# Rests of a bf16 split in a PSUM bank, and normalisations on ScalarE, in a two-layer attention, Mamba and mixture-of-experts kernel

## The edit

In the second layer, for batches 2 to 8: ScalarE copies dt * u to the bank `p_acc`; VectorE forms the rest there, in place, and reads it there again for the third part. Batch 1 keeps its rest in SBUF. So that the bank is free at that time, the shared expert's unit of batch b is done in the steps of batch b+1, its down matmul comes after the out-projection's (which now starts the accumulation), `result` moves from step 9 to step 12, and the first half of the out-projection waits for the third parts and moves from step 26 to 27. Batch 8's unit stays in batch 8. In the first layer, the layer norm and both normalisations for the second layer go from VectorE, which subtracted the mean and multiplied, to ScalarE, which applies scale and bias; VectorE makes the biases (minus mean times scale).

Core of the diff, with the semaphores' declarations and the calls of unchanged meaning left out:

```diff
...
         def root(b):
             pool.wait_ge(ln_var.sem, ln_var.at(b))
+            pool.wait_ge(ln_done.sem, ln_done.at(b - 1))
         def first_rest(b):
...
     def scalar(act):
-        start(act, [xt_copied, lat_copied, v_copied, sc_copied, exp_done, part1, part2, gated, xt2_copied, ht2_copied, eg_done])
+        start(act, [ln_done, pre_done, xt_copied, lat_copied, v_copied, sc_copied, exp_done, part1, part2, gated, xt2_copied, ht2_copied, eg_done])
+        def normalize(b):
+            act.wait_ge(ln_shift.sem, ln_shift.at(b))
+            act.wait_ge(xt_full.sem, xt_full.at(b - 1))
+            for t in range(TT):
+                ins = nc.scalar.activation(xn[:, t], x[:, -b % NX, t], ACT.Identity, bias=below[:, t:t + 1], scale=rstd[:, t:t + 1])
+            ins.then_inc(ln_done.sem, 1)
+
+        def pre_normalize(b):
+            act.wait_ge(pre_shift.sem, pre_shift.at(b, 2))
+            for t in range(TT):
+                ins = nc.scalar.activation(rows[:, TT * (b - 1) + t, 0:D], x1[:, b % 2, t], ACT.Identity, bias=below2[:, 0, t:t + 1],
+                                           scale=root2[:, 0, t:t + 1])
+            ins.then_inc(pre_done.sem, 1)
+            act.wait_ge(pre_shift.sem, pre_shift.at(b))
+            act.wait_ge(pre_full.sem, pre_full.at(b - 1, 2))
+            for t in range(TT):
+                ins = nc.scalar.activation(xnr[:, t], x1[:, b % 2, t], ACT.Identity, bias=below2[:, 1, t:t + 1], scale=rr[:, t:t + 1])
+            ins.then_inc(pre_done.sem, 1)
+
         def copy_xt(b):
...
                 if pre:
+                    pre_normalize(b - 2)
...
                 if b + 2 <= B:
+                    normalize(b + 2)
         def tail(k):
+            if k == 2:
+                pre_normalize(B)
...
             nc.vector.tensor_scalar(ve[:], mv[:, :, 1], EPS, None, ALU.add).then_inc(ln_var.sem, 1)
-        def normalize(b):
+        def shift_mean(b):
             dve.wait_ge(ln_rstd.sem, ln_rstd.at(b))
-            dve.wait_ge(xt_full.sem, xt_full.at(b - 1))
-            for t in range(TT):
-                ins = nc.vector.tensor_scalar(xn[:, t], x[:, -b % NX, t], mv[:, t, 0:1], rstd[:, t:t + 1], ALU.subtract, ALU.mult)
-            ins.then_inc(ln_done.sem, 1)
+            dve.wait_ge(ln_done.sem, ln_done.at(b - 1))
+            nc.vector.scalar_tensor_tensor(below[:], mv[:, :, 0], -1.0, rstd[:], ALU.mult, ALU.mult).then_inc(ln_shift.sem, 1)
         def rope_q(b):
...
             nc.vector.tensor_scalar(var2[:, 1], rr[:], EPS, None, ALU.add).then_inc(pre_stats.sem, 1)
-        def pre_normalize(b):
+        def pre_means(b):
             dve.wait_ge(pre_root.sem, pre_root.at(b))
-            nc.vector.tensor_tensor(rr[:], root2[:, 0], root2[:, 1], ALU.mult).then_inc(pre_done.sem, 1)
-            for t in range(TT):
-                ins = nc.vector.tensor_scalar(rows[:, TT * (b - 1) + t, 0:D], x1[:, b % 2, t], mv2[:, t, 0:1], root2[:, 0, t:t + 1],
-                                              ALU.subtract, ALU.mult)
-            ins.then_inc(pre_done.sem, 1)
-            dve.wait_ge(pre_done.sem, pre_done.at(b, 1))
-            dve.wait_ge(pre_full.sem, pre_full.at(b - 1, 2))
-            for t in range(TT):
-                ins = nc.vector.tensor_scalar(xnr[:, t], x1[:, b % 2, t], mv2[:, t, 0:1], rr[:, t:t + 1], ALU.subtract, ALU.mult)
-            ins.then_inc(pre_done.sem, 1)
+            nc.vector.tensor_tensor(rr[:], root2[:, 0], root2[:, 1], ALU.mult).then_inc(pre_shift.sem, 1)
+            dve.wait_ge(pre_done.sem, pre_done.at(b - 1))
+            nc.vector.scalar_tensor_tensor(below2[:, 0], mv2[:, :, 0], -1.0, root2[:, 0], ALU.mult, ALU.mult).then_inc(pre_shift.sem, 1)
+            dve.wait_ge(pre_shift.sem, pre_shift.at(b, 1))
+            nc.vector.scalar_tensor_tensor(below2[:, 1], mv2[:, :, 0], -1.0, rr[:], ALU.mult, ALU.mult).then_inc(pre_shift.sem, 1)
         def choose(grp):
...
                 if pre:
-                    pre_normalize(b - 2)
+                    pre_means(b - 2)
...
                 if b + 2 <= B:
-                    normalize(b + 2)
+                    shift_mean(b + 2)
...
         def pre_turn(b, i):
-            pe.wait_ge(pre_done.sem, pre_done.at(b, i + 2))
+            pe.wait_ge(pre_done.sem, pre_done.at(b, i + 1))
...
     for b in range(1, B + 1):
-        for m in range(1 + PAIRS):
-            pair = PAIRS * (b - 1) + m - 1 if m else None
-            if pair is None or pair < 2 * NPAIR:
-                plan.append((GROUPS * (b - 1) + GATE[m], b, pair, len(plan) + 1))
+        if b > 1:
+            plan.append((GROUPS * (b - 1) + GATE[0], b - 1, None, len(plan) + 1))
+        for m in range(PAIRS):
+            pair = PAIRS * (b - 1) + m
+            if pair < 2 * NPAIR:
+                plan.append((GROUPS * (b - 1) + GATE[m + 1], b, pair, len(plan) + 1))
+        if b == B:
+            plan.append((GROUPS * (b - 1) + GATE[2], b, None, len(plan) + 1))
...
             bring[place] = (*pairs[n // TT], n % TT)
+
+    def rest_of(b, s):
+        return rest[:, s] if b == 1 else p_acc
     def start(eng, mine):
...
                         load_ht(b + 2)
-                    if k == 12:
-                        load_xt(b + 2)
                 if nxt:
+                    if b > 1 and k == 12:
+                        load_xt(b + 1)
...
             nc.scalar.activation(part[:, s, 0], dtu[:, 1, s], ACT.Copy).then_inc(part1.sem, 1)
+        def copy_product(b, s):
+            if s:
+                act.wait_ge(part3.sem, part3.at(b, 1))
+            else:
+                act.wait_ge(res_done.sem, res_done.at(b - 2))
+            nc.scalar.activation(p_acc, dtu[:, 1, s], ACT.Copy).then_inc(product_copied.sem, 1)
+
         def second_part(b, s):
             act.wait_ge(rest1.sem, rest1.at(b, s + 1))
-            nc.scalar.activation(part[:, s, 1], rest[:, s], ACT.Copy).then_inc(part2.sem, 1)
+            nc.scalar.activation(part[:, s, 1], rest_of(b, s), ACT.Copy).then_inc(part2.sem, 1)
         def decay(b, k):
...
                     first_part(b + 1, (k - 19) // 4)
+                    copy_product(b + 1, (k - 19) // 4)
         def main(tail):
             act.wait_ge(before["x1"].sem, before["x1"].at(B))
+            act.sem_inc(product_copied.sem, ST)
...
         def second_rest(b, s):
             dve.wait_ge(part1.sem, part1.at(b, s + 1))
-            dve.wait_ge(dt_step.sem, dt_step.at(b, 2 * s + 2))
-            nc.vector.tensor_tensor(rest[:, s], dtu[:, 1, s], part[:, s, 0], ALU.subtract).then_inc(rest1.sem, 1)
+            if b == 1:
+                dve.wait_ge(dt_step.sem, dt_step.at(b, 2 * s + 2))
+                whole = dtu[:, 1, s]
+            else:
+                dve.wait_ge(product_copied.sem, product_copied.at(b, s + 1))
+                whole = p_acc
+            nc.vector.tensor_tensor(rest_of(b, s), whole, part[:, s, 0], ALU.subtract).then_inc(rest1.sem, 1)
         def third_part(b, s):
             dve.wait_ge(rest1.sem, rest1.at(b, s + 1))
-            nc.vector.tensor_tensor(part[:, s, 2], rest[:, s], part[:, s, 1], ALU.subtract).then_inc(part3.sem, 1)
+            nc.vector.tensor_tensor(part[:, s, 2], rest_of(b, s), part[:, s, 1], ALU.subtract).then_inc(part3.sem, 1)
         def inject(b, p, k):
...
         def result(b):
             dve.wait_ge(acc_full.sem, acc_full.at(b))
+            if b < B:
+                dve.wait_ge(down_done.sem, down_done.at(shared_unit[b]))
...
                     gate_last(q)
-                if old and k == (11 if b == B else 9):
+                if old and k == (12 if b <= B else 9):
...
             if j is None:
-                if t == 0:
+                if t == 0 and b == B:
                     ins = nc.tensor.matmul(p_acc[:, bass.ts(i, D)], sg[:, t, bass.ts(i, 128)],
-                                           shared[:, 2 * FF1 + 128 * t:2 * FF1 + 128 * t + 128], start=(t == 0 and i == 0), stop=False)
+                                           shared[:, 2 * FF1 + 128 * t:2 * FF1 + 128 * t + 128],
+                                           start=(b == B and t == 0 and i == 0), stop=(b < B and t == 1 and i == TT - 1))
...
         def out_proj(b, s):
             pe.wait_ge(y_done.sem, y_done.at(b, s + 1))
+            if s == 0 and b < B:
+                pe.wait_ge(res_done.sem, res_done.at(b - 1))
+                pe.wait_ge(part3.sem, part3.at(b + 1))
             for t in range(TT):
-                ins = nc.tensor.matmul(p_acc[:, bass.ts(t, D)], yt[:, s, bass.ts(t, 128)], w["wo1"][:, s], start=False, stop=(s == ST - 1 and t == TT - 1))
+                ins = nc.tensor.matmul(p_acc[:, bass.ts(t, D)], yt[:, s, bass.ts(t, 128)], w["wo1"][:, s],
+                                       start=(b < B and s == 0 and t == 0), stop=(b == B and s == ST - 1 and t == TT - 1))
         def batch(b, p, old, new, nxt, tail):
...
                         project_z(b + 2, (k - 26) // 3)
-                if new and k == 26:
```

(28 more changed lines are left out.)

## The program it belongs to

```python
xn = layernorm(x)                                            # first layer
x = x + attn(xn, Wq, bq, Wdown, bdown, Wup, bup, Wout, bout) + ffn(xn, w_gate, w_up, w_down)

xn = layernorm(x)                                            # second layer
x = x + mamba(rmsnorm(xn)) + (shared_expert(xn) + routed_top2_of_8(xn)) / 3

def mamba(h):                                                # 256 channels, 16 states each
    u, z = split(h @ in_proj_w)
    u = silu(causal_depthwise_conv(u))
    dt_r, Bm, Cm = split(u @ x_proj_w)
    dt = softplus(dt_r @ dt_proj_w + dt_proj_b)
    # along the 512 tokens, for every channel and state:
    #   hst = exp(dt * A) * hst + dt * u * B;   y = sum over states of hst * C
    return ((y + u * D) * silu(z)) @ out_proj_w
```

## Where the time went without the edit

| | |
|---|---|
| median of 3 runs | 1139.42 us (1135.68 to 1141.71) |
| the profiled execution | 1140.65 us, span in the profile 1138.9 us |
| VectorE (DVE) busy | 940.7 us, 83% of the span |
| TensorE (PE) busy | 834.1 us, 73% |
| GpSimd (POOL) busy | 605.2 us, 53% |
| ScalarE (ACT) busy | 528.1 us, 46% |
| inject, line 1943 | 256 of 680 ns, 174.0 us |
| ScalarE's cast of one 128x512 tile to bf16, line 1819 | 16 of 624 ns |

### Its profile

How to read it: one execution, slowest core, us unless ns; L and a number is a source line. 1 busy time by engine, 2 the same in 40 slices (tenths; PEclk the granted TensorE clock), 3 DMA queues, 4 the chain that set the end, 5 groups by cost and what they waited for, 6 DMA issues and landing times. The chain is left out here.

```text
span 1138.9 us, 12206 instructions
## 1 busy us (share of the span) xinstructions
PE 834.1 (73%) x3584; PEld 391.6 (34%) x3584; DVE 940.7 (83%) x1254; ACT 528.1 (46%) x792; POOL 605.2 (53%) x357
## 2 busy tenths in 40 slices
PE   3658778688787876587886888787787787754645
PEld 1113333233333323234543544444445444311111
DVE  2557878868787755689999999999899999999997
ACT  0012123131222343257687588685785786753330
POOL 1021122111212356237677777559777887679995
PEclk9569798987989787769999999898998998865665
DMA  4887557566653028451873772855855667536511
GB/s 124 220 182 170 160 143 182 155 156 175 151 133 99 15 82 212 139 145 42 230 207 86 189 219 80 208 141 131 221 155 136 175 162 161 129 69 128 111 19 33
DMA packets 85023, 161.48 MB, mean 142 GB/s; under 512 B 12603, under 2 KB 54748, under 8 KB 76636
## 3 DMA queue, kind: packets, MB, share of 16 engines
q1 hardware_dynamic: 73692, 152.26, 52.1%
q0 software_dynamic: 11264, 8.43, 4.3%
HBM read 116.26 MB, written 31.80 MB: 130 GB/s over the span
## 5 line engine op out<-in xcount | busy, mean ns | idle before, releaser
L1696 POOL TENSOR_TENSOR hs<-hs,c_rep 128x1024 f32<-128x1024 f32 x123 | 309.3, 2514 | 131.3 <-DVE hs L1951 130.9
L2065 PE MATMUL p_s_du<-block_in,spread 96*128 96x512 bf16 x256 | 112.5, 442 | 165.4 <-DVE hs L1951 165.0
L1943 DVE TENSOR_TENSOR p_s_du<-p_s_du,b_rep 128x512 f32<-128x512 f32 x256 | 174.0, 680 | 4.2 <-PE p_s_du L2065 4.0
L1951 DVE TENSOR_TENSOR_SCAN hs<-slots,p_s_du 128x512 f32<-128x512 f32 x108 | 131.8, 1220 | 11.1 <-DVE p_s_du L1943 0.5
L803 DVE TENSOR_TENSOR value_prod<-p_eb_y_acc,v 128x512 f32<-128x512 f32 x128 | 83.7, 683 | 51.3 <-PE p_eb_y_acc L1110 49.5
L2065 PEld LDWEIGHTS p_s_du<-block_in,spread 96*128 96x128 bf16 x256 | 25.8, 101 | 270.4 <-DVE hs L1951 241.5
L1951 DVE TENSOR_TENSOR_SCAN hs<-steps,p_s_du 128x512 f32<-128x512 f32 x88 | 107.4, 1220 | 9.1 <-issue 0.4
L1730 POOL DMA_INDIRECT y_xr<-moe_sums,position x64 | 106.3, 1661 | 11.5 <-issue 8.2
L517 POOL TENSOR_TENSOR sc<-ex,ex_part 128x1024 f32<-128x1024 f32 x8 | 17.0, 2128 | 172.8 <-ACT ex_part L623 172.8
L2079 PE MATMUL p_eb_y_acc<-hs,gather 128*32 128x512 f32 x512 | 82.8, 724 | 9.1 <-POOL hs L1696 4.2
L779 DVE TENSOR_TENSOR score_prod<-qb,p_k_misc 128x2048 f32<-128x2048 f32 x32 | 72.3, 2281 | 12.4 <-issue 6.7
(11 more groups left out here) (198 smaller groups left out, 1765.0 us busy)
## 6 DMA issues: line engine op xcount, KB each, us to landing
qb<-rq_rows SPq DMA_DIRECT2D x32, 1024.0 KB, 13.6
steps<-dt_rows SPq DMA_DIRECT2D x22, 1024.0 KB, 7.7
wm<-in_wmoe SPq DMA_DIRECT2D x46, 384.0 KB, 4.6
slots<-dt_rows SPq DMA_DIRECT2D x10, 1024.0 KB, 7.8
moe_rows<-zeros SPq DMA_DIRECT2D x8, 774.0 KB, 6.3
stack<-ex_part SPq DMA_DIRECT2D x96, 64.0 KB
block_in<-y_part SPq DMA_DIRECT2D x192, 32.0 KB
xg<-moe_rows SPq DMA_DIRECT2D x22, 258.0 KB, 4.4
```

Source lines behind the costliest of these rows:

```text
L1696: nc.gpsimd.tensor_tensor(hs[:, n:n + 2], hs[:, n:n + 2], c, ALU.mult)\
L1943: nc.vector.tensor_tensor(p_du[:, k % 2], p_du[:, k % 2], b_rep[p][:, order[k][3]], ALU.mult).then_inc(dbu_done.sem, 1)
L1951: nc.vector.tensor_tensor_scan(hs[:, n % NA], decay_of(b, k), p_du[:, k % 2], 0.0, ALU.mult, ALU.add).then_inc(scanned.sem, 1)
L2065: nc.tensor.matmul(p_du[:, k % 2], spread[:, i], block_in[:, (2 * b + s) % NB, j], start=True, stop=True).then_inc(du_full.sem, 1)
```

## Expected

VectorE was taken to bound the second layer and not quite the first. 29 us off, less 4.5 and 1.5, plus 8 in the first layer gave 31 us, shrunk a little: 1139.4 becomes about 1111 us, range 1098 to 1126.

## Timing with the edit

Change in run time: -3.7%.

The changed kernel takes 1099.16 us (median of 4 runs, 1090.35 to 1103.59) against 1140.57 us in the same comparison; the ratio is 0.9634, with a 95% interval of 0.9566 to 0.9702. The profiled execution took 1103.59 us, the slowest of the four; its span is 1101.8 us. Against the span before, 1138.9 us, 37.1 us are gone.

The account below looks back on a forecast made before the run.

Parts of the forecast that it names:

- 29 us off VectorE in the second layer: Second layer: with a PSUM operand, first rests fall from about 31 to 10 us, third parts from about 17.5 to 9.5.
- 6 us given back there: Second layer: ScalarE's copy lengthens the wait before the first rest, 4 to 5 us; new bank waits, 1 to 2 us.
- Net of the second layer, 23 us: Second layer: 29 us off VectorE, less 4.5 us for the copy and 1.5 us for waits on the bank.
- 8 us in the first layer: First layer: VectorE loses 28.8 us, gains about 5 us of tiny operations; about a third of the 24 us counts.
- Not quite the bound: First layer: VectorE is not quite the bound, as TensorE waits for the normalised tiles; about a third of 24 us counts.
- the 1.5 us per batch that I feared: First layer, part of the feared opposite case: ScalarE's normalising holds TensorE's queue 1.5 us per batch.
- ScalarE's four tiles take 0.4 us longer than VectorE's four: First layer: four 128x128 ScalarE operations at 0.36 us each take 0.4 us longer than VectorE's four.
- a reserve for further waits: Whole kernel: the 31 us sum was shrunk a little for waits that only a faster VectorE shows.
- The opposite case that I feared: Bank stalls VectorE or TensorE some 4 us in each of 7 batches, excess moves elsewhere: near 1150 us; slower, chance 0.06.

## Afterwards

### Why the prediction was right, and which terms were off

The main cause of the measured gain, as forecast, is that VectorE, which bounds the second layer (busy for 614.0 of its 668.1 us), no longer waits for GpSimd in the subtractions. The 32 subtractions that split the product into bf16 parts took 52.8 us with both operands in SBUF, and one of them 5.37 us, ending after two operations of GpSimd; with one operand of 28 of them in PSUM they take 21.9 us, 0.7 us each. The second layer's part alone made the kernel 21.5 us faster (1136.03 to 1114.52 us). With all of that part kept, but the operands in SBUF, the kernel took 1142.20 us (1136.03 us before), so the new order of the units is not the cause. With the old code and GpSimd's tensor operations left out around the splits, the same subtractions from SBUF took 23.3 us and the kernel 1099.46 us, so the wait is for GpSimd; in the trace of before, each of the 21 subtractions over 0.75 us ends 0.54 to 0.56 us after a GpSimd tensor operation. The Trainium skill says, in SBUF — State Buffer, Who interferes with whom, that a VectorE instruction with two SBUF inputs contends with a GpSimd instruction that reads SBUF, and that one with at most one SBUF input, outside the 2-port modes (which such a subtraction does not have), does not; the traces agree (1725 ns with two inputs from SBUF, 677 ns with one from PSUM, in one kernel).

Term by term:

- *29 us off VectorE in the second layer.* The two groups lost 30.9 us. Right. Most of the 2 us between is batch 1's four subtractions, which I had taken to cost 1 us each; they took 0.69 us before.
- *6 us given back there: 4 to 5 us by ScalarE's extra copy ahead of the first rest, 1 to 2 us on the bank.* The copy cost 3.6 us: of the 11.7 us that VectorE waited there before, 7.2 us were one wait in the first layer, and the six in the second layer went from 4.5 to 8.1 us. The second part was too small: VectorE's idle time in the second layer rose by 13.9 us between the two traces, and by some 9 us between the mean of two traces with the old second layer (54 and 60 us) and three with the new one (68, 67 and 64 us). The result waits for the shared expert's down matmul, 0.43 us in most batches, 5.6 us in all after the change and 2.6 us in the two other kernels with that part. The wait for the spread rose from 4.0 and 7.1 us to 10.0, 7.5 and 11.8 us. In each of these three, 4.8 to 4.9 us of it is one wait near the end of batch 7: the spread stands in TensorE's queue behind a sum over states that waits 4.2 us for GpSimd, and behind the out-projection, moved one step later. I had priced the move of the unit as nearly free because its amount of work stays the same. With the new order but the operands in SBUF the wait for the spread was 3.1 us, and with the old order and GpSimd's operations left out 3.6 us; so the new order alone does not bring the wait, and shorter subtractions alone, with GpSimd relieved, did not either.
- *Net of the second layer, 23 us.* It took 668.1 and 671.4 us in the two traces with the old second layer and 649.5, 647.1 and 641.3 us in the three with the new one: about 24 us in the mean. Right, with a larger gain and a larger loss than forecast.
- *8 us in the first layer, a third of the 24 us of work that VectorE loses there.* This term was too small. The first layer's part alone gained 13.0 us (1136.03 to 1123.04 us). What was off is the share, a third: of 18 us less work in the loop, 10 us came out as time, at the same mean granted clock (344.0 to 334.2 us at 0.88). "Not quite the bound" itself holds, since not all 18 us came out. When operations of the same size were given back to VectorE on constant data, while ScalarE kept normalising, the loop went back to 345.1 us. So VectorE's time is what counts there. ScalarE's slower operations cost at most the 1 us between 345.1 and 344.0 us over seven rounds, far from the 1.5 us per batch that I feared, although TensorE's waits for the tiles of the layer norm grew from 10.1 to 14.0 us in the loop.
- *ScalarE's four tiles take 0.4 us longer than VectorE's four.* Four operations of the layer norm kept VectorE busy for 8.4 / 8 = 1.05 us, and four times 0.36 us is 1.44 us, but the durations of neighbours overlap. In busy time the ScalarE row that I used gives 25.9 / 23 = 1.13 us for four, only 0.1 us more. Measured were 1.65 us, 0.3 to 0.6 us longer than VectorE's (1.05 to 1.33 us): the figure was met by luck.
- *The rest of the difference.* The two profiled executions differ by 18.4 us in the first layer's loop. Some 8 us of that is not the change: the loop with the old code took 352.6 us in the profile of before and 344.0 us in another kernel with the same first layer, at a mean granted clock of 0.85 and 0.88. The forecast of 1111 us lies 12 us above the measured 1099.16 us; 2 us (by the loop at equal clock) to 5 us (by the first layer's part alone) of it are the first layer's term, and 3 us were taken off the sum as a reserve for further waits. What is left is within the spread of the runs (the kernel before alone ran from 1122 to 1144 us over all comparisons), so it is in part luck that the time fell inside the range, 1 us above its lower end.

The opposite case that I feared, a bank that stalls VectorE by some 4 us per batch and an excess that moves to other operations, exists in kind. The result's new wait was 2.6 to 5.6 us in all and not 28. Part of the excess did move in a kernel where only the first of the two subtractions was freed: the second then took 1725 ns instead of 1226 ns in the mean, and the kernel was 12 us slower than with both freed. The change frees both.

### What to carry to other kernels

Look for an operation whose duration varies several times over at one shape: compare its minimum with its mean, and see which engine's operation ends just before it does. On the engine that bounds a stage, feed such an operation from PSUM, for all of a chain of dependent operations, even at the price of a copy by an engine with time to spare; then look at what the faster engine waits for next, and follow that wait back through the other queues: here 4.8 us at one place led through TensorE's queue to GpSimd once more. Before you read a difference of a few microseconds between two traces as the change's, compare a stretch whose code is the same in both.

### What the runs showed of the hardware that I had not expected

- A subtraction on VectorE that began at 860.95 us ended only after two operations of GpSimd, the second of which is recorded from 863.90 us on: a waiting VectorE was passed by a later operation of GpSimd. Five of the 21 long subtractions in that trace end after an operation of GpSimd recorded as starting 0.5 to 3.0 us after them. Spans on GpSimd are rough, so the order at the start is not certain; the two ends are 0.6 us apart.
- GpSimd's indirect DMAs are not what VectorE waits for: in the kernel in which GpSimd was kept quiet, a subtraction from SBUF recorded at 834.13 us took 0.69 us inside one recorded from 833.77 to 835.34 us.
- Code that was the same took 342.6 to 352.6 us in the first layer's loop, with a mean granted clock of TensorE of 0.89 and 0.85, although VectorE was busy for 260 us of it each time. The longest is that of the kernel before; the shortest is that of the kernel in which GpSimd was kept quiet in the second layer only:

```profile
117.30:459.90 342.60, 269.51 (x1216) 113.77 (x1216) 259.77 (x472) 93.80 (x128) 93.17 (x72) 0.89 0.55 140
```

- The clock does not explain every run: the kernel with the rests kept in SBUF had 0.83 in that loop and took 347.0 us, and the one whose first rest is written to SBUF had 0.86 and took 343.9 us.
